# Attention in MLA form with FFN blocks: two latent buffers, loads on ACT's queue, row maxima in one transfer, and the output product in three fp32r passes

**Profile.** The page is one execution under the profiler, slowest core; times in us unless marked ns, Lnnn a source line. Parts: engine busy times, 40 slices in busy tenths (PEclk is TensorE's granted clock), DMA queues, the critical chain, the costliest instruction groups (busy, mean ns, idle before and its releaser), DMA issues.

```text
span 769.2 us, 12510 instructions
## 1 busy us (share of the span) xinstructions
PE 732.6 (95%) x4260; PEld 598.6 (78%) x4260; DVE 473.8 (62%) x840; ACT 364.6 (47%) x696; POOL 281.2 (37%) x250
## 2 busy tenths in 40 slices
PE   8779999899999999999889999999999999999997
PEld 8766767676776866766568888888788888888886
DVE  5788868787786867866746353534565664536233
ACT  3548566666657657465754233332233333333221
POOL 7676767576675766564732000000001000000000
PEclk9999999999999999999999999999999999999999
DMA  9143424224142232414201300000000000000000
GB/s 303 27 118 83 110 54 119 45 67 119 37 125 54 59 105 50 109 46 115 55 15 49 138 1 1 0 0 1 1 1 0 1 1 0 28 1 27 1 28 28
DMA packets 51785, 40.79 MB, mean 53 GB/s; under 512 B 32401, under 2 KB 40209, under 8 KB 51601
## 3 DMA queue, kind: packets, MB, share of 16 engines
q1 hardware_dynamic: 51584, 39.75, 19.1%
q10 hardware_dynamic: 144, 0.33, 0.1%
HBM read 26.16 MB, written 2.23 MB: 37 GB/s over the span
## 4 chain that ended last, share of the span: by engine, by line
PE 87%; DVE 7%; issue 4%; POOL 1%; ACT 0%; DVEq 0%; SPq 0%; ACTq 0%; POOLq 0%
PE ps L83 20%; PE ps L84 20%; PE ps L85 19%; PE ps L439 8%; PE ps L422 7%; PE ps L396 3%; PE ps L295 3%; DVE Qt L926 2%; PE ps L384 1%; DVE negmax L907 1%; PE ps L383 1%; PE ps L301 1%; PE ps L589 1%; DVE QT_lo L813 1%; PE ps L330 1%
## 5 line engine op out<-in xcount | busy, mean ns | idle before, releaser
L1057 DVE SCALAR_TENSOR_TENSOR htmp<-ps,silu 128x512 f32<-128x512 f32 x64 | 44.3, 692 | 141.0 <-PE ps L85 131.5
L907 DVE TENSOR_REDUCE negmax<-ps 128x4 fp32r<-128x1024 f32 x64 | 78.2, 1222 | 62.8 <-PE ps L396 62.0
L1257 POOL TENSOR_TENSOR mrstd<-mvare,half 128x4 f32<-128x4 f32 x12 | 16.4, 1367 | 265.7 <-DVE mvare L1034 265.7
L626 ACT ACTIVATE H_hi<-htmp 128x512 fp32r<-128x512 f32 x80 | 50.6, 632 | 128.2 <-DVE htmp L1057 128.2
L774 ACT ACTIVATE silu<-ps 128x512 f32<-128x512 f32 x80 | 47.8, 598 | 106.4 <-PE ps L85 106.4
L1170 POOL TENSOR_TENSOR Qt<-Qt,turned 128x512 f32<-128x512 f32 x64 | 83.3, 1301 | 30.5 <-issue 19.9
L1218 POOL TENSOR_TENSOR rows_s<-rows_s,sprod 128x768 f32<-128x768 f32 x40 | 75.3, 1882 | 44.2 <-ACT sprod L626 44.2
L675 ACT ACTIVATE E<-ps 128x512 f32<-128x512 f32 x128 | 72.4, 591 | 20.7 <-PE ps L85 15.7
L926 DVE TENSOR_TENSOR Qt<-ps,cs_s 64x1024 f32<-64x1024 f32 x63 | 77.4, 1228 | 2.9 <-PE ps L384 1.0
L84 PE MATMUL ps<-Wd_lo,H_hi 128*128 128x256 f32 x256 | 72.4, 283 | 0.0
L85 PE MATMUL ps<-Wd_hi,H_lo 128*128 128x256 f32 x256 | 72.4, 283 | 0.0
(11 more groups left out here) (164 smaller groups left out, 1863.9 us busy)
## 6 DMA issues: line engine op xcount, KB each, us to landing
rB<-rdram SPq DMA_DIRECT2D x64, 128.0 KB, 3.0
turned<-Qt SPq DMA_DIRECT2D x126, 64.0 KB, 2.0
basis_s<-in_basis SPq DMA_DIRECT2D x8, 768.0 KB, 4.3
Wn<-rows_s SPq DMA_DIRECT2D x8, 384.0 KB, 5.7
X<-in_x SPq DMA_DIRECT2D x8, 256.0 KB, 3.2
QT_hi<-negmax SPq DMA_DIRECT2D x128, 1.0 KB, 2.0
wo_s<-in_wo SPq DMA_DIRECT2D x4, 512.0 KB, 4.0
out_x<-X SPq DMA_DIRECT2D x4, 512.0 KB, 2.9
```

The costliest lines, as they stand in the source:

```text
L626: return act.activation(dst, src, ACT.Copy, **kw)
L907: dve.tensor_reduce(negmax[:, n % 2, :, :], ps[:, 0:2, :].rearrange("p i (j k) -> p i j k", k=SEQ), AX.X, ALU.max, negate=True).then_inc(m ...
```

**Old kernel.**

| | before |
|---|---|
| median of 3 runs | 773.79 us (773.04 to 775.78) |
| profiled execution, its own time | 771.42 us |
| its span | 769.2 us |
| mean granted TensorE clock | 0.996 |
| busy: PE, PEld, DVE, ACT, POOL | 95%, 78%, 62%, 47%, 37% |
| chain that ended last | PE 87%, DVE 7%, issue 4%, POOL 1% |

**Computes.**

```python
    x = L0_attn_a_hidden_states
    x = x + _L0_attn_a_ref(_layernorm(x, axis=-1), ...)
    x = x + _L0_ffn_ref(_layernorm(x, axis=-1), ...)
    x = x + _L0_attn_b_ref(_layernorm(x, axis=-1), ...)
    x = x + _L0_ffn_ref(_layernorm(x, axis=-1), ...)
...
        q_latent = _layernorm(hidden_states @ q_a_w.T, q_a_ln_w, q_a_ln_b)
        q_nope = (q_latent @ q_b_w.T).reshape(B, S, N_HEADS, D_NOPE)
        q_rope = (q_latent @ q_rope_w.T).reshape(B, S, N_HEADS, D_ROPE)
        kv_latent = _layernorm(kv_latent, kv_a_ln_w, kv_a_ln_b)
        kv_dec = (kv_latent @ kv_b_w.T).reshape(B, S, N_HEADS, D_NOPE + D_V)
...
        scores = jnp.einsum('bqhd,bkhd->bhqk', q, k) * scale
        probs = jax.nn.softmax(scores, axis=-1)
        attn = jnp.einsum('bhqk,bkhd->bqhd', probs, v)
        attn = attn.reshape(B, S, N_HEADS * D_V)
        return attn @ o_w.T
```

**Change tried.** The output product (output) takes the scaled sums and the joined weights as two fp32r parts each, in three passes, where it was one fp32 product. For that ACT rounds the scaled sums (sums_hi), GpSimd subtracts (sums_lo), DVE makes the second part of the weights (output_rest), and output runs two steps later. The latents of queries (ql1, ql2) get two buffers, and a sequence's split waits for the queries of two sequences back, where it waited for those of the one before. The maxima of a pair go to QT in one transfer, with rows in another order (row q of a pair is 2p+i for partition p and half i). The loads of basis and ctrl, the rows of FFN weights, x and wo are issued from ACT, where SyncE issued them. DVE splits queries one step earlier in its order, and takes the residual at s = 7. In the last four steps key_scores stand behind values and output.

```diff
--- before.py
+++ after.py
@@ -130,8 +130,8 @@
         xaT = pair(attn, "xaT", [P, KT, SEQ])
-        ql1 = pair(attn, "ql1", [P, SEQ])
-        ql2 = one(attn, "ql2", [P, SEQ], F32R)
+        ql1 = pair(attn, "ql1", [P, 2, SEQ])
+        ql2 = one(attn, "ql2", [P, 2, SEQ], F32R)
         zq = one(attn, "zq", [P, TT, QL])
@@ -155,7 +155,8 @@
         rB = one(attn, "rB", [P, 2, 2 * SEQ])
-        Bo = one(attn, "Bo", [P, PAIRS, HID])
+        Bo = pair(attn, "Bo", [P, PAIRS, HID])
+        un = pair(attn, "un", [P, 2, 2 * SEQ])
         negmax = one(attn, "negmax", [P, 2, TT, 2], F32R)
...
@@ -379,9 +382,9 @@
                     h, cols = 2 * idx + j, bank[:, j * SEQ:(j + 1) * SEQ]
-                    f32r_matmul3(pe, cols, Wq1[0][:, h, :], Wq1[1][:, h, :], ql1[0][:], ql1[1][:], True, False)
-                    pe.matmul(cols, lhsT=Wq2s[:, h, :], rhs=ql2[:], start=False, stop=False, skip_group_check=True)
-                    last = pe.matmul(cols, lhsT=Wq2l[:, h, :], rhs=ql2[:], start=False, stop=True, skip_group_check=True)
+                    f32r_matmul3(pe, cols, Wq1[0][:, h, :], Wq1[1][:, h, :], z_hi, z_lo, True, False)
+                    pe.matmul(cols, lhsT=Wq2s[:, h, :], rhs=z2, start=False, stop=False, skip_group_check=True)
+                    last = pe.matmul(cols, lhsT=Wq2l[:, h, :], rhs=z2, start=False, stop=True, skip_group_check=True)
                 last.then_inc(q_full, 1)
@@ -393,7 +396,7 @@
                 for j in range(2):
-                    last = pe.matmul(S1[i][:, j * SEQ:(j + 1) * SEQ], lhsT=QT[0][:, slot, i * P:(i + 1) * P, j],
+                    last = pe.matmul(S1[i][:, j * SEQ:(j + 1) * SEQ], lhsT=QT[0][:, slot, :, j].rearrange("p (q i) -> p i q", i=TT)[:, i, :],
                                      rhs=kT[0][:, b % 2, :], start=True, stop=True)
@@ -401,7 +404,7 @@
                 pe.wait_ge(qT_lo, n + 1)
-                pe.wait_ge(row_set[n % 2], 32 * (n // 2 + 1))
+                pe.wait_ge(row_set[n % 2], 16 * (n // 2 + 1))
                 if n > 0:
@@ -427,17 +430,17 @@
                 b, g = divmod(m, GROUPS // NB)
-                pe.wait_ge(un_done, m + 1)
+                pe.wait_ge(un_lo, m + 1)
                 if m == 0:
-                    pe.wait_ge(bo_kept, PAIRS // 2)
+                    pe.wait_ge(bo_rest, PAIRS // 2)
                 if g == 0 and b > 0:
...
                         rows = slice(e * SEQ + i * P, e * SEQ + (i + 1) * P)
-                        last = pe.matmul(O[:, i * HID:(i + 1) * HID], lhsT=usum[:, m % USUMS, rows], rhs=Bo[:, p, :],
-                                         start=p == 0 and i == 0, stop=p == PAIRS - 1, skip_group_check=True)
+                        last = f32r_matmul3(pe, O[:, i * HID:(i + 1) * HID], un[0][:, m % 2, rows], un[1][:, m % 2, rows],
+                                            Bo[0][:, p, :], Bo[1][:, p, :], p == 0 and i == 0, p == PAIRS - 1)
                 last.then_inc(o_added, 1)
@@ -477,21 +480,23 @@
                     query(t, s + LEAD)
-                if 0 < n < LAST and n % 2 == 0:
+                if 0 < n < LAST - 4 and n % 2 == 0:
                     key_scores(n, 0)
                     key_scores(n, 1)
+                if n == PAIRS // 2 + 2:
+                    join_output(3)
                 if n % 2 == 0 and 0 <= n // 2 - 1 < GROUPS:
                     values(n // 2 - 1)
-                if n % 2 == 0 and 0 <= (n - 6) // 2:
-                    output((n - 6) // 2)
-                if 0 < n < LAST and n % 2 == 1:
+                if n % 2 == 0 and 0 <= (n - 8) // 2:
+                    output((n - 8) // 2)
+                if 0 < n < LAST and (n % 2 == 1 or n >= LAST - 4):
                     key_scores(n, 0)
...
                     latents(t, 1, 1, O)
-                if 2 <= n <= PAIRS // 2 + 1:
-                    join_output(n - 2)
+                if 3 <= n <= PAIRS // 2 + 1:
+                    join_output(n - 3)
                 if s == 4 and b + 2 < NB:
@@ -503,7 +508,7 @@
                 if n == LAST:
-                    output(GROUPS - 2)
+                    output(GROUPS - 3)
@@ -562,7 +567,10 @@
                     inner(t, j, Wb_, mUP[:, j % 2, :], up_full)
-                    if first and j == 2:
+                    if first and j < 2:
+                        if j == 1:
+                            output(GROUPS - 2)
+                    elif first and j == 2:
                         output(GROUPS - 1)
@@ -643,10 +651,10 @@
                 t.need(act, f_full, 5, 5 * dj + 5 - sooner)
-                if dj:
-                    t.need(act, q_full, 8, 8)
-                copy(ql1[0][:], bank[:, 0:SEQ])
-                copy(ql2[0:QK2, :], bank[0:QK2, SEQ:2 * SEQ]).then_inc(f_hi, 1)
+                t.need(act, q_full, 8, 8 * (dj - 1))
+                par = (t.b + dj) % 2
+                copy(ql1[0][:, par, :], bank[:, 0:SEQ])
+                copy(ql2[0:QK2, par, :], bank[0:QK2, SEQ:2 * SEQ]).then_inc(f_hi, 1)
...
@@ -680,8 +688,15 @@
                 if m >= USUMS:
-                    act.wait_ge(o_added, m - USUMS + 1)
+                    act.wait_ge(un_lo, m - USUMS + 1)
                 copy(usum[:, m % USUMS, :], U).then_inc(u_copied, 1)
+
+            def sums_hi(m):
+
+                act.wait_ge(un_done, m + 1)
+                if m >= 2:
+                    act.wait_ge(o_added, m - 1)
+                copy(un[0][:, m % 2, :], usum[:, m % USUMS, :]).then_inc(un_hi, 1)
@@ -693,6 +708,31 @@
                 last.then_inc(tap_mul, 1)
+
+            def load_taps(b):
+
+                if b > 0:
+                    act.wait_ge(tap_mul, b * TAPS)
+                act.dma_start(basis_s[:].rearrange("p m c -> p (m c)"), basis[b]).then_inc(basis_loaded, 16)
+                act.dma_start(ctrl_s[:], ctrl[b]).then_inc(basis_loaded, 16)
+
+            def rows(b):
+
+                if b == 0:
+                    act.wait_ge(bo_kept, PAIRS // 2)
+                act.wait_ge(tap_add, (b + 1) * (TAPS - 1))
+                act.dma_start(Wn[:, :, b, :], rows_s[:]).then_inc(rows_kept, 16)
+
+            def next_x(b):
+
+                tiles = slice(b * TT, (b + 1) * TT)
+                act.dma_start(X[:, :].rearrange("p (t d) -> p t d", d=HID)[:, tiles, :],
+                              x.rearrange("t p d -> p t d")[:, tiles, :]).then_inc(x_loaded[b], 16)
+
+            def output_heads(r):
+
+                heads = slice(4 * r, 4 * r + 4)
+                act.dma_start(wo_s[:, heads, :], wo[:, heads, :]).then_inc(o_loaded[r], 16)
@@ -719,31 +759,45 @@
                     split_k(t, 1)
-                if s == 3 and 1 <= b < NB - 1:
-                    split_q(t, 1)
                 if n == 3:
...
                     split_q(t, 1, U)
-                if 3 <= n <= PAIRS // 2 + 2:
-                    output_weights(n - 3)
+                if 4 <= n <= PAIRS // 2 + 2:
+                    output_weights(n - 4)
                 if n + 2 < LAST:
                     q_split(n + 2)
+                if n < 4:
+                    output_heads(n)
+                if n == 1:
+                    next_x(2)
+                if s == 5 and b + 3 < NB:
+                    next_x(b + 3)
+                if s == 0 and b >= 1 and n < LAST:
+                    rows(b - 1)
+                if s == 3 and 1 <= b < NB - 1:
+                    split_q(t, 1)
                 if s == 5 and b + 2 < NB:
...
                     q_nope(t, s + LEAD)
+                if n == PAIRS // 2 + 2:
+                    output_weights(3)
+                if n % 2 == 1 and 0 <= (n - 5) // 2:
+                    sums_hi((n - 5) // 2)
+                if s == 7 and n + 1 < LAST:
+                    load_taps(b + 1)
                 if s == 2 and b >= 1 and b + 2 < NB:
...
                         tap_products(t, m)
-                if 0 < n < LAST and n % 2 == 0:
+                if 0 < n < LAST - 4 and n % 2 == 0:
                     exps(n, 0)
...
                     u_copy(n // 2 - 1)
-                if 0 < n < LAST and n % 2 == 1:
+                if 0 < n < LAST and (n % 2 == 1 or n >= LAST - 4):
                     exps(n, 0)
...
@@ -775,6 +833,8 @@
                     copy(H[0][:, j % 4, :], htmp[:, j % 2, :]).then_inc(h_hi, 1)
+                    if k == 0 and least == 0 and j == 1:
+                        sums_hi(GROUPS - 1)
                     if j == 2 and not (k == len(BLOCKS) - 1 and least == NCH - 1):
...
@@ -875,8 +936,9 @@
                 t.need(dve, f_hi, 3, 3 * dj + 3 - sooner)
-                minus(ql1[1][:], bank[:, 0:SEQ], ql1[0][:])
-                minus(ql2[QK2:P, :], bank[0:QK2, SEQ:2 * SEQ], ql2[0:QK2, :]).then_inc(f_lo, 1)
+                par = (t.b + dj) % 2
+                minus(ql1[1][:, par, :], bank[:, 0:SEQ], ql1[0][:, par, :])
+                minus(ql2[QK2:P, par, :], bank[0:QK2, SEQ:2 * SEQ], ql2[0:QK2, par, :]).then_inc(f_lo, 1)
...
@@ -903,9 +966,16 @@
                 if n >= 2:
```

(78 more changed lines are left out.)

**Outcome.** The kernel now needs 1.4% more time.

The changed kernel takes 785.36 us (median; 784.83 to 786.75) where the kernel before, on the same chip, takes 774.78 us: a ratio of 1.0141, with a 95% interval of 1.0114 to 1.0168. It is slower by about 11 us, where 20 us less had been forecast. The profiled execution took 785.14 us with a span of 783.3 us. The FFN blocks begin at 423.53 us of the trace, at 411.17 us before, so 12.4 us of the 14.1 us by which the span grew lie in attention.

What follows compares the result with a forecast made beforehand. The prediction took TensorE to bound the kernel in attention. From 773.8 us it took 15.7 for the output product and 5 for the gaps, and added 1 at the FFN switch: 754 us, range 745 to 763 us.

Steps and rivals of the forecast that it cites:

- The output product gives back 0.49 us a group, 15.7 us: In attention, three fp32r passes for each of four products take 1.44 us a group instead of 1.93; 32 groups.
- TensorE is the path, so what counts is its time and the gaps: In a stretch of attention TensorE is busy 49.56 of 52 us, with gaps of 2.4 us, or 5%.
- The shorter queue of SyncE and the second latent buffer take 5 us from the gaps: In attention, with the earlier query split, they save an estimated 0.6 us for each of 8 sequences, about 5 us.
- The wait that the prediction had pointed at: Near the split of the latents, one of the gaps: 1.12 us of issue.
- At the switch to the FFN 1 us: Where attention gives way to the FFN, ACT waits for the last scaled sums; 1 us was added.
- The strongest other side is longer lists of ACT and GpSimd: DVE, ACT and GpSimd become the path; each attention step grows 0.35 us, about 777 us; slower given 0.04.
- 79% and 69% had been forecast: Over some 385 us of attention, new copies and subtractions lift GpSimd from 67% to about 79%, ACT from 63% to about 69%.
- The prediction's aside, loads waiting in ACT's queue: Within the slower case: above all ACT, with loads that wait in its queue, becomes the path; no size of its own.

**Why the prediction was wrong.**

The main cause of the slowdown is two parts of the change that the prediction priced at nothing or as a gain: the new row order, by which row_scores takes its weights at a step of four elements, and the loads of basis, ctrl, x, wo and the rows of FFN weights, issued from ACT. They overlap: with the row order and the two transfers of the maxima restored the kernel took 782.3 us, which isn't clear of noise, with the loads put back on SyncE 775.7 us, and with both restored 763.8 us, against 785.4 us for the full change and 772.5 to 774.8 us for the kernel before. Each alone, put on the kernel before, slows it: the row order with its single transfer to 784.8 us (ratio 1.0163), the loads to 784.9 us (ratio 1.0144). The single transfer isn't to blame: with two transfers in the new row order the changed kernel took 789.0 us.

**"The output product gives back 0.49 us a group, 15.7 us."** Right in sign, mis-sized. Twelve passes were priced at 0.12 us each, 1.44 us. The trace has 1.62 us against 1.93: the first pass right behind the fp32 product of values takes 0.32 us. That is 0.31 x 32 = 10 us. No run shows this product alone with both causes undone; with row order and loads as before, what is left of the change took 763.8 us, 10.4 us less than the kernel before.

**"TensorE is the path, so what counts is its time and the gaps."** The rule was right, but its time was not summed over all it does. The prediction left out row_scores, whose weights the diff takes with a new step. One weight load went from 196 to 324 ns, and four matmuls of row_scores from 0.48 to 0.93 us, each of 64 steps: 29 us of TensorE, almost twice the predicted gain. On the kernel before the order cost 12 us, because TensorE had waits in which the rest disappeared: two steps at the end of a sequence grew by 0.82 us, two near the start of the next, which a chain of DVE sets, by 0.09 us. The Trainium skill, SBUF — State Buffer, in the section "Door 1: The DMA port swizzle", states that SBUF has lines of 16 bytes and that accesses want at least two hits in each line for full bandwidth; it also puts the step that is free for fp32 at 4 elements. The traces agree with two hits in a line, 196 ns at a step of two beside 191 ns for contiguous weights, and not with the second statement: a step of four took 324 ns.

**"The shorter queue of SyncE and the second latent buffer take 5 us from the gaps."** Wrong for the queue, and this is where the reasoning failed most. The loads didn't leave the chip's transfers; they left the place in SyncE's order that kept them behind the maxima. ACT issues 768 KB of basis in the last step of a sequence, at six of seven starts within 0.04 us of the maxima, and these take 5.0 to 6.3 us to land there instead of 2.0 to 2.4; key_scores waits for them. In the kernel before with only the loads moved, TensorE stands still for 2.15 us at one such start, and the sequence's first pair of steps took 13.25 us instead of 10.78. The Trainium skill, DMA: Bandwidth & Descriptors, in the section "Issuing engines are not separate DMA queues", states that transfers from ScalarE, SyncE and GpSimd interleave on the same 16 engines, and that issuing from several saves only the sequencer's own time. The traces agree that a second issuer gave no second path: with the basis issued 1.0 to 1.1 us ahead, the maxima landed after 4.0 us where SyncE had issued it and after 4.1 us where ACT had. So it is the moment that costs, as far as two starts of each kernel can tell. With the basis issued from SyncE 1.0 to 2.3 us ahead of the maxima, in the kernel with both causes undone, they landed after 2.5 to 4.0 us, TensorE waited at three starts, and the time was still 763.5 us: the seven first pairs took 76.1 us together instead of 71.7, and the pairs behind them were shorter by about as much.

For the rest of that term the size, 0.6 us for each sequence, was near. With both causes undone, and so without the shorter queue, six sequences (pairs 8 to 56) took 11.0 us less than in the kernel before. The output product explains 24 x 0.31 = 7.4 us of it, which leaves 3.5 us, 0.6 us a sequence. The wait that the prediction had pointed at, near the split of the latents, went from 1.12 to 0.55 us; elsewhere in a sequence two steps gained or lost up to about 1 us, so that the sum came out near is in part luck. Whether the second latent buffer or one of the new orders did it, no run tells.

**Why undoing one part hid the other.** With the row order restored TensorE does about 20 us less work, yet only 3 us are saved. It arrives earlier at the wait for the late maxima, idles 2.40 us instead of 0.91 at one start of a sequence, and then its granted clock falls: a pass of 512 columns took 0.43 us, the level of 1.2 GHz, where it took 0.23 at 2.4 GHz. The clock fell so at five of seven starts, and the seven first pairs of steps took 97.6 us together, against 88.1 us in the changed kernel and 71.7 us with both causes undone. The mean granted clock was 0.987 to 0.991 in the changed kernel's four executions, 0.981 to 0.985 with the row order restored, and 0.988 to 0.996 once the loads were back on SyncE too. The slow weight loads had filled a wait.

**"At the switch to the FFN 1 us."** Near in size, but not for the reason given, a wait of ACT: with row order and loads restored, the time from the first FFN matmul to the end grew from 358.0 to 359.7 us, and one more output group now runs there, 1.6 us that only moved out of attention.

**The start was not priced at all.** With both causes undone, pairs 2 to 6 still took 29.4 us where they took 25.6, and 31.9 us in the full change; at pair 8 that kernel was 2.8 us behind the kernel before. DVE's new order and the output weights, one step later and in two parts, lie there; none was tried alone.

**"The strongest other side is longer lists of ACT and GpSimd."** Not the cause: those lists are as long in the kernel of 763.8 us. GpSimd went from 203 to 248 us busy of the 308 us from 72 to 380 us, 81%, and ACT to 217 us, 71%, without setting the pace; 79% and 69% had been forecast, though the prediction's own terms add up to 78% and 68%. The prediction's aside, loads waiting in ACT's queue, named the right part with the wrong mechanism: in the changed kernel's trace ACT waits for TensorE's results alone around the load at 181.26 us, and what the load holds up is the maxima.

**What to carry to other kernels.**

When a diff changes the access pattern of a matmul's weights, price it: the price is on TensorE, not on the transfer that the new layout saves. Where the trace has no row for the new step, as here, where it had two elements but not four, that is a risk to name. Before a large load goes to another queue, ask which small, awaited transfer it was kept behind by the old order. And where undoing a suspect gives back little, look for a wait that the suspect had been filling, and undo both.

**What the runs showed of the hardware.**

- A weight load of 128x128 fp32r took 191 ns contiguous, 196 ns at a step of two elements and 324 ns at a step of four, and a 256-column matmul behind a load at step four took 0.23 us instead of 0.12.
- A transfer of 2 KB issued together with one of 768 KB landed after 5.0 to 6.3 us instead of 2.0 to 2.4, just behind the large one in the start shown (186.3 against 185.7 us), though another engine issued it. Transfers of 1 KB issued about 1 us behind it landed after 4.0 to 4.1 us from either engine's load, and 1.9 us behind it after 2.5 to 2.8 us.
- Behind a wait of 2.40 us in dense work the granted clock fell for one pair of steps: values took 2.98 us instead of 1.87, and the pair of steps 14.14 us, where it took 10.45 us with the loads back on SyncE, without wait and fall. It isn't the length of the wait alone: in the kernel before with only the loads moved, the clock stayed at 1.00 behind waits of 2.15 and 2.67 us.
